# Four-row softmax sums of the last two batches' tiles taken from TensorE to GpSimd, and the tiles' other work placed in other steps

### What is the reference?

```python
xn = _layernorm(x)
w_log = (xn @ Wcmp + bcmp).reshape(Bq, C, 4)          # one logit per row
w_cmp = softmax(w_log, axis=-1)                       # over four rows
entries = einsum('bcr,bcrh->bch', w_cmp, xn.reshape(Bq, C, 4, HID))
ck = apply_rope(rmsnorm(entries @ Wk + bk, kn_w), block_ends)
cv = entries @ Wv + bv
q  = apply_rope(rmsnorm(xn @ Wq + bq), pos)           # 16 heads
# sparse: top 8 of q.ck; local: softmax over a window of 128 before and the own rows
merged = (ctx_sparse + ctx_local) * 0.5
out = x + merged @ Wo + bo + fp8(xn * 0.5) @ fp8(W2 * 0.5) * 4
```

### Which lines change?

For tiles 16 to 31 the logits no longer go through `logits`, `group_max`, `exp_w`, `weights4` and `entries`. The logits, one a partition, are written to DRAM and read back as 32 x 4 (`spread`, `gather`); VectorE subtracts the maximum, ScalarE takes the exponential and its sum, VectorE divides; the weights are written and read back to all partitions (`give`, `widen`); GpSimd adds the high and the low half of the transposed tile, multiplies it by the weights and folds four columns into one. The buffer `xt` has three slots instead of four. Tiles 16 on start four steps earlier (`tile_base`), their compressed keys follow 12 to 14 steps behind instead of 7 to 9 (`BLOCK_LAGS`), and the feed-forward of these tiles alternates with the next tile's transposes (`turn_ffn`) instead of with sums.

```diff
-XR, QR = 4, 2
+XR, QR = 3, 2
...
 def tile_base(t):
-    return t - AHEAD if t < 8 else 14 + 6 * (t - 8) if t < 16 else 64 * (t // 8 - 1) + 9 + 7 * (t % 8)
+    return t - AHEAD if t < 8 else 14 + 6 * (t - 8) if t < 16 else 64 * (t // 8 - 1) + 5 + 7 * (t % 8)
...
-LAGS = {"stats": (0, 0, 0), "power": (0, 0, 0), "norm": (1, 1, 1), "turn": (2, 2, 3), "hi": (2, 2, 3), "lo": (2, 2, 3),
-        "max": (2, 2, 3), "ew": (3, 3, 4), "wm": (3, 3, 4), "et": (3, 4, 8), "park": (3, 3, 4)}
+LAGS = {"stats": (0, 0, 0, 0), "power": (0, 0, 0, 0), "norm": (1, 1, 1, 1), "turn": (2, 2, 3, 3), "hi": (2, 2, 3, 3),
+        "lo": (2, 2, 3, 3), "max": (2, 2, 3, None), "ew": (3, 3, 4, None), "wm": (3, 3, 4, None), "et": (3, 4, 8, None),
+        "park": (None, None, 4, 4), "spread": (None, None, None, 2), "gather": (None, None, None, 3),
+        "below": (None, None, None, 4), "share": (None, None, None, 5), "give": (None, None, None, 6),
+        "widen": (None, None, None, 7), "whole": (None, None, None, 5), "weigh": (None, None, None, 9),
+        "fold": (None, None, None, 10)}
 
-BLOCK_LAGS = {"kv": (4, 5, 7), "put": (4, 5, 7), "rope": (4, 5, 7), "turn": (6, 6, 9), "hi": (6, 6, 9), "lo": (6, 6, 9)}
+BLOCK_LAGS = {"kv": (4, 5, 7, 12), "put": (4, 5, 7, 12), "rope": (4, 5, 7, 12), "turn": (6, 6, 9, 14), "hi": (6, 6, 9, 14),
+              "lo": (6, 6, 9, 14)}
...
 def ffn_base(t):
-    return 64 * (NB - 1) + 2 + 7 * t // 2 if t < NL else tile_base(t) + 5
+    if t < NL:
+        return 64 * (NB - 1) + 2 + 7 * t // 2
+    return tile_base(t) + 4
...
+def ffn_due(s):
+    for t in range(NTT):
+        if ffn_base(t) + (3 if t < NL else 6) == s:
+            return t
+    return None
...
+            def spread(t):
+                n = t - NL
+                e.wait_ge(S["wl"], t + 1)
+                e.dma_start(spread_l[t].rearrange("(p a) -> p a", a=1), smt[:, t % 2, 2:3]).then_inc(S["d_g0"], 16)
...
+            def widen(t):
...
+                e.dma_start(wide[:, :], bc(spread_w[t], 128)).then_inc(S["d_g3"], 16)
...
-            def entries_ffn(t, f):
+            def turn_ffn(t, f):
...
                 for kt in range(KT):
                     c = slice(kt * 128, (kt + 1) * 128)
-                    m = e.matmul(entries_of(t)[:, kt * 32:(kt + 1) * 32], xt[:, t % XR, c], wm[:, :], start=True, stop=True)
+                    m = e.transpose(bT[:, c], xt[:, t % XR, c], ident)
...
                     last = e.matmul(bY[:, :], q8[:, ffn_pos(f) % QR, c], w2q[:, kt, :], start=kt == 0, stop=kt == KT - 1)
...
-                if tile_at(s, "turn") is not None:
-                    logits(tile_at(s, "turn"))
+                if tile_at(s, "max") is not None:
+                    logits(tile_at(s, "max"))
...
+            def exp_4(t):
...
+                e.activation(e4, l4, ACT.Exp, accum_out=sum4).then_inc(S["lw"], 1)
...
+            def below_max(t):
...
+                e.tensor_reduce(top4, l4, mybir.AxisListType.X, ALU.max).then_inc(S["lm"], 1)
...
+                e.tensor_scalar(l4, l4, top4, None, ALU.subtract, ALU.bypass).then_inc(S["lm"], 1)
...
+            def whole_x(t):
+                e.wait_ge(S["lo_x"], t + 1)
+                e.tensor_tensor(xf[:, :, :], f32(xsh[:, :, :]), f32(xsl[:, :, :]), ALU.add).then_inc(S["xf"], 1)
+
+            def weigh(t):
...
+                w = wide[:, :].unsqueeze(1).broadcast_to([128, KT, 128])
+                e.tensor_tensor(xf[:, :, :], xf[:, :, :], w, ALU.mult).then_inc(S["xf"], 1)
+
+            def fold(t):
...
+                e.tensor_tensor(x4[:, :, 0:2], x4[:, :, 0:2], x4[:, :, 2:4], ALU.add).then_inc(S["xf"], 1)
...
+                e.tensor_tensor(et[:, :, (t % 4) * 32:(t % 4 + 1) * 32], x2[:, :, :, 0], x2[:, :, :, 1],
+                                ALU.add).then_inc(S["put_et"], 1)
```

More of the change, by code:

```diff
@@ L43 @@
     "kscale hi_qk pl hi_p lo_p lo_cv sq el es put_v hi_c wohi hi_x b8 ew put_et css hi_ck c8 "
-    "lo_qk rs raw t1 krest add ngr mc m8 ttr mr nm lo_c acc wolo bs ba xv xn wl dg lo_x "
-    "eg re wm init nb cke cm crest cadd cks lo_ck bl rsc isc wk tab ctab rs0 "
[2 rows of a table removed]
+    "lo_qk rs raw t1 krest add ngr mc m8 ttr mr nm lo_c acc wolo xv xn wl dg lo_x "
+    "eg re wm init nb cke cadd cks lo_ck bl isc wk tab ctab rs0 "
[2 rows of a table added]
     "d_r0 d_r1 d_r2 d_r3 d_r4 d_r5 d_r6 d_r7 "
@@ L88, in tile_base @@
 def tile_base(t):
-    return t - AHEAD if t < 8 else 14 + 6 * (t - 8) if t < 16 else 64 * (t // 8 - 1) + 9 + 7 * (t % 8)
-LAGS = {"stats": (0, 0, 0), "power": (0, 0, 0), "norm": (1, 1, 1), "turn": (2, 2, 3), "hi": (2, 2, 3), "lo": (2, 2, 3),
-        "max": (2, 2, 3), "ew": (3, 3, 4), "wm": (3, 3, 4), "et": (3, 4, 8), "park": (3, 3, 4)}
-BLOCK_LAGS = {"kv": (4, 5, 7), "put": (4, 5, 7), "rope": (4, 5, 7), "turn": (6, 6, 9), "hi": (6, 6, 9), "lo": (6, 6, 9)}
+    return t - AHEAD if t < 8 else 14 + 6 * (t - 8) if t < 16 else 64 * (t // 8 - 1) + 5 + 7 * (t % 8)
[7 more added lines that the diff above has]
+              "lo": (6, 6, 9, 14)}
 def tile_at(s, stage):
     for t in range(NTT):
-        early = 2 if stage == "et" and t >= 8 and t % 8 == 7 else 0
-        if tile_base(t) + LAGS[stage][min(t // 4, 2)] - early == s:
+        early = 2 if stage == "et" and t == NL - 1 else 0
+        lag = LAGS[stage][min(t // 4, 2) + (t >= NL)]
+        if lag is not None and tile_base(t) + lag - early == s:
             return t
@@ L108, in block_at @@
     for k in range(NTT // 4):
-        late = 2 if k >= 2 and k % 2 == 0 else 0
-        if tile_base(4 * k + 3) + BLOCK_LAGS[stage][min(k, 2)] + late == s:
+        late = 0 if k < 2 or k % 2 else 2 if 4 * k < NL else 1
+        if tile_base(4 * k + 3) + BLOCK_LAGS[stage][min(k, 2) + (4 * k >= NL)] + late == s:
             return k
@@ L227, in build @@
         et = sb("et", [128, KT, 128])
+        xf = sb("xf", [128, KT, 128])
         wkv = sb("wkv", [128, KT, 256])
@@ L246, in build @@
         junkd = xsl[:, :, :].rearrange("p a b -> p (a b)").bitcast(BF16)[:, 0:512]
+        spread_l = nc.dram_tensor("spread_l", (NTT, 128), F32, kind="Internal").ap()
+        spread_w = nc.dram_tensor("spread_w", (NTT, 128), F32, kind="Internal").ap()
         dg = sb("dg", [128, 128])
@@ L264, in build @@
         wrow = P[:, 1, 0, 0:256]
+        l4, e4, w4 = wm[0:32, 0:4], wm[0:32, 4:8], wm[0:32, 12:16]
+        top4, sum4, inv4 = wm[0:32, 8:9], wm[0:32, 9:10], wm[0:32, 10:11]
+        junke = eg[:, :, :].rearrange("p a b -> p (a b)").bitcast(BF16)[:, 0:512]
+        wide = dg
         bQK = ps("bQK", [128, 512])
@@ L283, in f32, with logits_of, entries_of @@
             return ap.bitcast(F32)
+        def logits_of(t):
+            return (bY if t >= FIRST_TILES else bS[1])[:, 0:128]
+        def entries_of(t):
+            return (bY if t < FIRST_TILES else bT)[:, 0:128]
         def rows(t):
@@ L309, in qk_of @@
             return w[:, :, 0:p + 1:p, :]
-        def logits_of(t):
-            return (bY if t >= FIRST_TILES else bS[1])[:, 0:128]
         def out_of(u):
@@ L320, in turned_ck @@
             return (bT if k else bS[0])[:, 0:128]
-        def entries_of(t):
-            return (bY if t < 8 else bT)[:, 0:128]
         def bias_of(u, h):
@@ L461, in park_x, with gather, give @@
                 e.dma_start(xs[t, 1], pair(f32(xsl[:, :, :]))).then_inc(S["d_xs"], 16)
+            def spread(t):
+                n = t - NL
+                e.wait_ge(S["wl"], t + 1)
+                e.dma_start(spread_l[t].rearrange("(p a) -> p a", a=1), smt[:, t % 2, 2:3]).then_inc(S["d_g0"], 16)
+            def gather(t):
+                n = t - NL
+                if n:
+                    e.wait_ge(S["lw"], n)
+                else:
+                    e.wait_ge(S["et"], NL)
+                e.wait_ge(S["d_g0"], 16 * (n + 1))
+                e.dma_start(l4, spread_l[t].rearrange("(g r) -> g r", r=4)).then_inc(S["d_g1"], 16)
+            def give(t):
+                n = t - NL
+                e.wait_ge(S["wq"], 2 * n + 2)
+                e.dma_start(spread_w[t].rearrange("(g r) -> g r", r=4), w4).then_inc(S["d_g2"], 16)
+            def widen(t):
+                n = t - NL
+                if n:
+                    e.wait_ge(S["xf"], 3 * n - 1)
+                else:
+                    e.wait_ge(S["bc"], NL)
+                e.wait_ge(S["d_g2"], 16 * (n + 1))
+                e.dma_start(wide[:, :], bc(spread_w[t], 128)).then_inc(S["d_g3"], 16)
             def fetch_x(t):
@@ L556, in run_sync @@
                     double(2 * (s // 64 + 1))
-                if s >= 64 and s % 64 == 2 and s < NU:
+                if s >= 64 and s % 64 == 3 and s < NU:
                     double(2 * (s // 64) + 1)
@@ L582, in run_sync @@
                     load_w2(W2_STEPS.index(s + 2))
-                t = ffn_at(s, 5)
+                t = ffn_at(s, 8)
                 if t is not None and t >= NL:
                     park_ini(t)
+                t = ffn_at(s, 5)
                 if t is not None and t < NL:
```

(131 more changed lines are left out.)

### What does the profiler show before the change?

One profiled execution on the slowest core, in us unless ns is written; L12 is line 12 of the kernel. 1 busy time (PEld: TensorE's weight loads), 2 busy tenths in 40 slices (PEclk: granted clock), 3 DMA queues, 4 the chain that ended last, 5 costly groups with the idle time before them and its releaser, 6 DMA issues. The chain is left out here.

```text
span 2492.2 us, 56206 instructions
## 1 busy us (share of the span) xinstructions
PE 2462.4 (99%) x15574; PEld 2190.6 (88%) x15606; DVE 1996.7 (80%) x6637; ACT 1675.3 (67%) x4866; POOL 1749.7 (70%) x3150
## 2 busy tenths in 40 slices
PE   7999999999999999999999999999999999999998
PEld 6888888888888988888888889888888888888887
DVE  7788888888778887787777888887878878888786
ACT  5667777767666677667666666767676666666665
POOL 6787787776786666666677766666667767676674
PEclk9999999999999999999999999999999999999999
DMA  5433233333332122121441221221235213212301
GB/s 159 136 107 113 71 109 115 117 109 117 123 119 82 52 90 90 60 90 43 151 150 53 81 82 60 90 86 64 78 124 166 94 59 100 75 61 94 98 10 52
DMA packets 183530, 232.36 MB, mean 93 GB/s; under 512 B 19762, under 2 KB 101172, under 8 KB 183220
## 3 DMA queue, kind: packets, MB, share of 16 engines
q1 hardware_dynamic: 182644, 228.50, 28.3%
q10 hardware_dynamic: 576, 0.26, 0.1%
HBM read 162.64 MB, written 65.01 MB: 91 GB/s over the span
## 5 line engine op out<-in xcount | busy, mean ns | idle before, releaser
L1598 POOL TENSOR_TENSOR t<-raw,tB 128x128 f32<-128x128 f32 x512 | 226.4, 464 | 593.8 <-DVE raw L1167 593.7
L987 ACT ACTIVATE ch<-bVC,blT 128x128 fp32r<-128x128 f32 x512 | 160.5, 365 | 511.1 <-PE bVC L726 511.1
L631 PE MATMUL bQK<-wh,xh 128*128 128x512 f32 x1024 | 424.4, 414 | 0.0
L632 PE MATMUL bQK<-wl,xh 128*128 128x512 f32 x1024 | 403.8, 394 | 0.0
L633 PE MATMUL bQK<-wh,xl 128*128 128x512 f32 x1024 | 401.4, 392 | 0.0
L1542 POOL TENSOR_TENSOR r<-ss,mh 128x4 f32<-128x4 f32 x256 | 286.4, 1119 | 60.1 <-DVE ss L1175 57.5
L647 PE MATMUL bVC<-wh,xh 128*128 128x256 f32 x1024 | 310.0, 303 | 0.0
L954 ACT ACTIVATE P<-P,nm,r 128x256 f32<-128x256 f32 (+1 forms) x512 | 295.3, 583 | 0.0
L1203 DVE CUSTOM_DVE_ANT_0 P<-bS,cst 128x256 f32<-128x256 f32 (+1 forms) x512 | 204.2, 399 | 110.5 <-PE bS L679 106.1
L649 PE MATMUL bVC<-wh,xl 128*128 128x256 f32 x1024 | 289.4, 283 | 0.0
L648 PE MATMUL bVC<-wl,xh 128*128 128x256 f32 x1024 | 289.0, 282 | 0.0
(11 more groups left out here) (188 smaller groups left out, 7617.9 us busy)
## 6 DMA issues: line engine op xcount, KB each, us to landing
wh<-kept SPq DMA_DIRECT2D x144, 256.0 KB, 4.1
wl<-kept SPq DMA_DIRECT2D x144, 256.0 KB, 4.6
kept<-wh SPq DMA_DIRECT2D x48, 256.0 KB, 3.2
kept<-wl SPq DMA_DIRECT2D x48, 256.0 KB, 3.4
woh<-kepto SPq DMA_DIRECT2D x48, 256.0 KB, 3.2
wol<-kepto SPq DMA_DIRECT2D x48, 256.0 KB, 3.7
ini<-in_hidden_states SPq DMA_DIRECT2D x24, 256.0 KB, 4.5
xs<-xsh SPq DMA_DIRECT2D x24, 256.0 KB, 2.5
```

Source lines behind the costliest of these rows:

```text
L631: e.matmul(bQK[:, :], a, b, start=kt == 0, stop=False)
L632: e.matmul(bQK[:, :], a, bl, start=False, stop=False)
L1598: last = e.tensor_tensor(t2[:, :, :, d_], raw[:, u % 2, :, :, s_], tB[:, :, u % 8, d_].unsqueeze(1).broadcast_to([128, 2, 2, 32]), ALU.mult)
```

### How long did it take before?

| | |
|---|---|
| time, median of 3 runs (lowest to highest) | 2493.68 us (2493.09 to 2493.99) |
| the profiled execution's own span | 2492.2 us |
| mean granted TensorE clock | 1.000 |
| busy TensorE matmul / weight load | 2462.4 us (99%) / 2190.6 us (88%) |
| busy VectorE / ScalarE / GpSimd | 1996.7 us (80%) / 1675.3 us (67%) / 1749.7 us (70%) |
| TensorE's longest idle: waits for `xt` at the start | 10.4 us in all |
| matmul records of the alternating sums, for tiles 16 on | 112, mean 234 ns |

### Did it help?

Run time stayed within half a per cent, down by 0.31%.

| | before | after |
|---|---|---|
| time, median (lowest to highest) | 2493.4 us (2492.8 to 2493.99), 7 runs | 2485.34 us (2484.36 to 2486.89), 7 runs |
| ratio, 95% interval | | 0.9969 (0.9959 to 0.9979) |
| the profiled execution's own span | 2492.2 us | 2484.7 us |

The kernel became 8.1 us faster; by the interval the gain is 5 to 10 us.

What follows compares the result with a forecast made beforehand. The prediction took TensorE to bound the kernel where the change acts: 2493.7 us, less 13 us removed, plus 1 us of new waits, gives 2481.7 us. It forecast 2481.5 us, range 2476 to 2489.

Steps and rivals of the forecast that it cites:

- What bounds the kernel: In the stretch of batches 1 and 2, TensorE is busy 94.95 of 95 us, so removed work comes off nearly in full.
- The size of what was removed: On TensorE, four-row sums and logits matmul of 16 tiles: 0.75 to 0.85 us a tile, 12 to 14 us in all.
- what the alternation hides: On TensorE, transposes alternating with the feed-forward may hide 0.0 to 0.1 us of their weight loads a tile.
- The new waits: TensorE waiting for GpSimd's added work, which stands in order before work TensorE needs: 1 us allowed.
- four small DMAs: Transfers added for each of the 16 tiles, listed beside three steps of GpSimd work, with no time given for them.
- strongest way to the other side: GpSimd passes delay normalised probabilities; TensorE waits 0.5 us in 48 steps, giving 2505 us; slower by over 0.2%: chance 0.06.
- Its length: GpSimd's added sum of both halves, weighting and two folds: about 3.7 us a tile, fitting in its free time.

### Why the gain was right in kind and a third smaller than forecast

**What bounds the kernel: right.** The prediction said that TensorE, busy 94.95 of 95 us in the stretch of the tiles, sets the pace, so that what leaves its order comes off the end. With products of the old kind put back beside each transposed tile, and nothing else changed, the kernel took 2500.4 us against 2485.3, and 13 of the 16 pipeline steps of that kind grew by 0.93 to 0.95 us. This is the main cause of the measured gain of 8.1 us: with the logits and the four-row sums of 16 tiles, 13.2 us left TensorE's order, and part of it came back as waits.

**The size of what was removed: right.** Predicted were 0.75 to 0.85 us a tile and 12 to 14 us in all, from distances between starts in the timeline. The traces show 0.67 us gone where a tile was transposed, 1.43 us where it was summed, and 1.31 us added where the transposes now alternate with the feed-forward: 0.79 us a tile, 13.2 us in all. The prediction allowed 0.0 to 0.1 us for what the alternation hides, and that is what the steps show: transposes in a step of their own add 0.45 or 0.54 us and a feed-forward of its own 0.88, together 1.33 to 1.42 us where the pair adds 1.31.

**The new waits: the step that failed.** The prediction allowed 1 us for them. The pair of traces shows 6.0 us, net, and the medians leave 5.1 us (13.2 less 8.1). So the time was 2485.3 us where 2481.5 was forecast, inside the range of 2476 to 2489 because that was wide. Three things make up the better part.

The largest is the store of the logits, which the prediction counted as one of "four small DMAs" at no price. A tile's 128 logits go to DRAM as 128 packets of 4 bytes into the same 512 bytes. It took 7.6 us until the read behind it could be issued, and transfers issued meanwhile came late: a half of `Wo` landed 8.3 us after issue instead of 3.4. In most steps nobody waits for such a transfer. In steps 93 and 157 the fetch of `Wo`, which can't be issued before the last use of the old one and is needed in the next step, comes 3 us behind a store, and TensorE waited. With one packet of 512 bytes in its place the two steps were 1.26 and 1.60 us shorter, and the kernel took 2483.4 us. With the 128 packets kept but 512 bytes apart, the store in step 93 landed in 1.4 us and both waits went too (2484.5 us). This is shown.

The second is GpSimd's work, which the prediction named as its strongest way to the other side. Its length was right (3.6 us a tile, 3.7 forecast), and it priced the wait through GpSimd's own order, at 0.5 us in 48 steps. Where TensorE did come to wait, the pass had cost through VectorE: an operation with two inputs in SBUF that started behind it waited for its end. One `nm`, the small operation ahead of the exponentials, 0.16 us long, took 1.05 us. What hung on it came 0.4 us later, so that a later VectorE operation met a second GpSimd operation, one of the feed-forward, and took 1.39 us instead of 0.41. With the two large passes cut to one column, TensorE's steps 90 and 154 were 0.66 us shorter each, 1.3 us in all, and the kernel's median did not move (2485.9 us, with runs from 2484.6 to 2488.9). Shown for these steps; for the time as a whole it is below what the runs resolve.

The third is 1.0 us in steps 28 and 29, where the change does next to nothing. There VectorE's `nm` started 0.14 us before a GpSimd operation in the kernel before, and 0.15 us behind it after. It took 1.15 us instead of 0.16, and the steps became longer. This is read from the traces, in which the changed kernel and its four variants all show it (1.15 to 1.17 us), so it is not the chance of one execution. Why the two engines' phase moved there was not tried.

About 0.8 us, net, remain: waits of at most 0.35 us each, less old ones that went; no run was made for them. The traces place the largest: 0.3 us ahead of the tile's transposes in steps 93 and 157, and 0.3 us ahead of the output projection in steps 100 and 164, where the kernel before had the same 0.3 us in steps 104 and 168. Their cause stays open.

### What carries over to other kernels?

When work moves from a full engine to one with room, price three things: what leaves the full engine, by distances of starts; the time that the new owner's operations take from VectorE, one by one, and not as a share; and what each new DMA does to the transfers behind it, above all to one that has no lead. A hundred small writes into one short stretch of DRAM are not a small DMA: write them apart, or as one row. A gain of some us of 2,500 is better judged by comparing steps than by medians, for three quarters of the steps of the two kernels here agree within 0.02 us.

### What did the runs show of the hardware?

A DMA of 128 packets of 4 bytes to neighbouring places of DRAM was not complete for 7.1 to 9.1 us in the 14 of 16 cases where SyncE stood waiting for it, while its packets were recorded within about 1.1 us of its issue, and reads issued behind it landed 5 us late. The same packets 512 bytes apart completed in 1.4 us in nine of 16 cases and in 2.2 to 3.5 us in the others, and the reads behind them landed in 3.6 us. Which distance is enough was not measured. The Trainium skill, "DMA: Bandwidth & Descriptors", section "Back-pressure in remote DMA", tells of transfers between cores that stalled writes stall the other queues of the same DMA engine too. Here it was writes of one core to DRAM that held up the reads behind them.

Second, 0.3 us in the relative phase of VectorE and GpSimd went with 1.0 us of TensorE's time in steps 28 and 29, with the same instructions on both sides.
